# Idle fp16 matmuls between the recurrence's matmuls of an LSTM decoder

### What is the reference?

```python
def step(carry, xw):
    h, c = carry
    z = xw + h @ U
    i, f, g, o = jnp.split(z, 4, axis=-1)
    i = jax.nn.sigmoid(i)
    f = jax.nn.sigmoid(f)
    g = jnp.tanh(g)
    o = jax.nn.sigmoid(o)
    c = f * c + i * g
    h = o * jnp.tanh(c)
    return ((h, c), h)
...
h_fwd = _lstm(x @ Wf + bf, Uf, reverse=False)
h_bwd = _lstm(x @ Wb + bb, Ub, reverse=True)
latent = jnp.concatenate([h_fwd, h_bwd], axis=-1)
rep = jnp.broadcast_to(latent[:, None, :], (x.shape[0], x.shape[1], 2 * H))
dec = _lstm(rep @ Wd + bd, Ud, return_sequences=True)
return dec @ Wo + bo
```

### What does the change do?

`busy(n)` issues n matmuls with `ident16` as weights, 384 columns of fp16 from the decoder's weights as moving data, and columns 128 to 511 of the PSUM bank `p_small` as target; nobody reads the result and nobody waits for it. Six of them stand ahead of the decoder, two behind the recurrence of every step, and two between the seeds and the recurrence of each step whose slot has no matmul of the feed-forward layer (all steps of the first chunk; slots 0, 4, 5, 10, 14 and 15 of the others). The centred activations of the feed-forward layer move from `p_small` to `p_x1`.

```diff
@@ -719,7 +719,7 @@
                 elif u == 2:
                     pe.wait_ge(S["h2"], k + 1)
-                    mm(p_small[:, 0:CC], Bc("center"), h2[:, :]).then_inc(S["fcen"], 1)
+                    mm(p_x1[:, 0:CC], Bc("center"), h2[:, :]).then_inc(S["fcen"], 1)
...
@@ -743,14 +743,24 @@
+            MLP_SLOTS = (1, 2, 3, 6, 7, 8, 9, 11, 12, 13)
+
+            def busy(n):
+
+                for _ in range(n):
+                    mm(p_small[:, 128:512], ident16[:, :], Ua[:, 1024:1408])
+
             def dec_body(k, behind, extra={}):
                 for u in range(CH_T):
                     seed(lambda part: zcs[part][:, :], k * CH_T + (T + u))
                     if behind:
                         mlp(u, k - 1)
+                    if not behind or u not in MLP_SLOTS:
+                        busy(2)
                     if u in extra:
                         extra[u]()
                     recur(0, 2, k * CH_T + (T + u))
+                    busy(2)
...
@@ -762,6 +772,7 @@
+            busy(6)
             dec_body(0, False)
             with pe.Fori(1, CHUNKS - 1) as k:
                 dec_body(k, True)
@@ -915,8 +926,8 @@
                 if u == 1:
                     act.wait_ge(S["fcen"], k + 1)
-                    act.activation(sq[:, :], p_small[0:D, 0:CC], ACT.Square).then_inc(S["fsq"], 1)
-                    act.copy(cen[:, :], p_small[0:D, 0:CC]).then_inc(S["cenc"], 1)
+                    act.activation(sq[:, :], p_x1[0:D, 0:CC], ACT.Square).then_inc(S["fsq"], 1)
+                    act.copy(cen[:, :], p_x1[0:D, 0:CC]).then_inc(S["cenc"], 1)
```

### What does the profiler show before the change?

One profiled execution on the slowest core, in us unless ns is written; L12 is line 12 of the kernel. 1 busy time (PEld: TensorE's weight loads), 2 busy tenths in 40 slices (PEclk: granted clock), 3 DMA queues, 4 the chain that ended last, 5 costly groups with the idle time before them and its releaser, 6 DMA issues.

```text
span 737.6 us, 32558 instructions
## 1 busy us (share of the span) xinstructions
PE 599.0 (81%) x11870; PEld 517.2 (70%) x11870; DVE 501.9 (68%) x3749; ACT 315.6 (43%) x1954; POOL 78.7 (11%) x251
## 2 busy tenths in 40 slices
PE   6996879999999999999997566776776777677763
PEld 5765669999999999999986455555565555555542
DVE  5774777778777777777776556665665666566664
ACT  2675445555555555555554233333333333333330
POOL 7755000000000000000000010011011011101101
PEclk9998555555555555555555555555555555555555
DMA  8990000000000000000000000000000000000000
GB/s 320 398 371 1 3 3 4 2 0 0 0 0 0 0 0 0 0 0 0 0 2 3 2 1 1 0 0 0 0 0 0 0 0 0 0 0 0 1 1 22
DMA packets 5458, 20.97 MB, mean 28 GB/s; under 512 B 2593, under 2 KB 2595, under 8 KB 3238
## 3 DMA queue, kind: packets, MB, share of 16 engines
q1 hardware_dynamic: 3846, 19.64, 7.0%
q0 software_dynamic: 768, 0.53, 0.2%
q10 hardware_dynamic: 800, 0.20, 0.1%
HBM read 19.98 MB, written 0.39 MB: 28 GB/s over the span
## 4 chain that ended last, share of the span: by engine, by line
issue 85%; PE 6%; POOL 5%; DVE 2%; DMA 1%; POOLq 1%; ACT 1%; SPq 0%; DVEq 0%
POOL rt L452 2%; PE p_b L464 1%; PE p_a L464 1%; PE zA L464 1%; POOL ru L452 1%; PE p_x L464 1%; DMA X<-xg 1%; POOL rstd L452 1%; PE zB L464 1%; DVE qsum L953 1%; POOLq L451 1%; PE p_x L512 0%; DVE beats L1262 0%; PE p_small L464 0%; ACT qk L791 0%
## 5 line engine op out<-in xcount | busy, mean ns | idle before, releaser
L901 ACT ACTIVATE p_x<-G 128x8 f32<-128x8 f32 x576 | 103.8, 180 | 218.7 <-DVE G L1139 218.7
L1152 DVE TENSOR_TENSOR ha<-osc,p_x 128x8 f16<-128x8 f32 x576 | 93.7, 163 | 94.0 <-ACT p_x L901 93.9
L1133 DVE SCALAR_TENSOR_TENSOR prod<-G 128x16 f32<-128x16 f32 x576 | 101.1, 176 | 80.3 <-ACT G L896 77.8
L464 PE MATMUL zA<-ha,Ua 128*128 128x8 f16 x1152 | 113.2, 174 | 50.1 <-DVE ha L1152 45.7
L464 PEld LDWEIGHTS zA<-ha,Ua 128*128 128x128 f16 x1152 | 81.0, 104 | 83.2 <-DVE ha L1152 73.8
L896 ACT ACTIVATE G<-zA 128x24 f32<-128x24 f32 x384 | 73.2, 191 | 128.8 <-PE zA L464 127.2
L464 PE MATMUL zA<-ha,Ul 128*128 128x8 f16 x1152 | 105.6, 168 | 0.0
L1139 DVE SCALAR_TENSOR_TENSOR G<-prod 128x8 f32<-128x8 f32 x576 | 95.9, 166 | 6.6
L1145 DVE TENSOR_SCALAR osc<-G 128x8 f32<-128x8 f32 x576 | 94.8, 165 | 0.0
L464 PE MATMUL zA<-hb,Ua 128*128 128x8 f16 x1152 | 92.6, 174 | 0.6 <-DVE hb L1158 0.2
L464 PEld LDWEIGHTS zA<-ha,Ul 128*128 128x128 f16 x1152 | 85.4, 108 | 0.0
(11 more groups left out here) (255 smaller groups left out, 1818.9 us busy)
## 6 DMA issues: line engine op xcount, KB each, us to landing
X<-xg SPq DMA_DIRECT2D x8, 1024.0 KB
XT<-xt SPq DMA_DIRECT2D x8, 1024.0 KB, 12.4
ca<-packa SPq DMA_DIRECT2D x1, 1024.0 KB, 17.2
ca<-packa SPq DMA_DIRECT2D x1, 978.5 KB, 16.3
ca<-packa SPq DMA_DIRECT2D x1, 264.5 KB, 2.9
emb<-table,hidx POOLq DMA_INDIRECT x16
out<-fin SPq DMA_DIRECT2D x2, 96.0 KB, 1.9
out<-fin ACTq DMA_DIRECT2D x2, 96.0 KB, 1.9
```

What stands on the lines that cost most here:

```text
L464: return pe.matmul(o, l, r, start=start, stop=stop, skip_group_check=True)
L901: act.activation(tc[d], G[d][:, 1 - par, 0, :], ACT.Tanh, scale=0.5).then_inc(L["tanhc"][d], 1)
L1133: v.scalar_tensor_tensor(prod[d][:, :, :], G[d][:, par, 2:4, :], 1.0, G[d][:, par, 0:2, :], ALU.add, ALU.mult).then_inc(L["prod"][d], 1)
L1152: v.tensor_tensor(ha[d][:, :], osc[d][:, :], tc[d], ALU.mult).then_inc(L["ha"][d], 1)
```

### What were the times without the change?

| What | Value |
|---|---|
| time, median of 3 (lowest to highest) | 739.43 us (739.21 to 739.71) |
| the profiled execution's own time | 739.52 us |
| its span | 737.6 us |
| TensorE matmul (PE) busy | 599.0 us, 81% |
| TensorE weight load (PEld) busy | 517.2 us, 70% |
| VectorE (DVE) busy | 501.9 us, 68% |
| ScalarE (ACT) busy | 315.6 us, 43% |
| mean granted clock of TensorE | 0.546 of full speed |

### What happened to the run time?

The kernel now needs 1.2% more time.

The changed kernel took 748.83 us (median of 4 runs, 748.46 to 750.06) against 739.53 us: 1.0125 times as long, 95% interval 1.0113 to 1.0136. It is 9.3 us slower, and the time lies above the range of the prediction.

The account below looks back on a forecast made before the run. The prediction took the decoder as bound by one chain through TensorE, ScalarE and VectorE, 1.62 us a step; 0.045 us saved in each of 192 steps, 9 us, from 739.53 us gave 731 us, range 719 to 746 us.

Parts of the forecast that it names:

- Likeliest case, the clock holds for most of the decoder: Decoder: idle matmuls nearly fill the step at 1.2 GHz, so the clock rises and mostly holds; 731 us.
- a clock that stays low, falls back or swings: Decoder: staying at or falling back to 1.2 GHz gives 755 us (15%); swinging between levels gives about 743 us (15%).
- a stretch of the image tokens with 3.66 of 4 us busy: Sign that the clock follows activity: mean 0.65 there, against 0.50 with 1.27 of 4 us busy.
- Full clock is worth 0.045 us a step, 9 us: Last matmuls before ScalarE, 0.28 us on the chain: 2.4 GHz saves 0.045 us a step, times 192 steps, 9 us.
- Swinging between levels would give about 743 us: Decoder: the clock swings between levels instead of holding; about 743 us, chance 15%.
- The idle matmuls cost nothing at full clock: TensorE's two holes per decoder step, roughly 0.3 and 0.6 us: at 2.4 GHz the idle matmuls fit and cost nothing.
- A column takes one cycle: Idle matmuls, an assumption: two of them last 0.64 us at 1.2 GHz and 0.32 us at 2.4 GHz.

Follow-up runs that it names:

- run 88: Not a run label: in the profiled run of the changed kernel, 88 of 191 decoder periods ran at 1.2 GHz, mean 1.704 us.

### Why was the prediction wrong?

The change lets TensorE run idle matmuls of 384 columns in the two holes of each decoder step, so that the clock gate grants the full clock. The prediction was 731 us; it measured 748.83 us against 739.53.

The main cause of the slowdown: the clock does not hold, and at half the clock two idle matmuls (0.64 us of columns, 0.80 us from first start to last end) outlast the hole of 0.34 us in which they stand, between the matmuls of the recurrence and the seeds of the next step, so that the seeds and then the recurrence of the next step queue behind them. In the profiled run 88 of 191 decoder periods ran at 1.2 GHz and took 1.704 us on average where the kernel before takes 1.627, which is 6.8 us. With one idle matmul in each place the clock stayed at 1.2 GHz, the mean period was 1.627 us and the kernel took 742.03 us, 2.0 us above the kernel before, all of it at the start of the decoder. With two in every place, also in the steps with feed-forward work, the clock was 2.4 GHz throughout 186 of 191 periods and the kernel took 741.14 us against 740.06 for the kernel before in the same series. The matmuls cost where they do not fit, and not by themselves; none of the variants was faster than the kernel before.

- *Likeliest case, the clock holds for most of the decoder*: wrong, and this is the step that failed first. It held in the first chunk of 16 steps, where each step has four idle matmuls, and swung from the moment that ten of sixteen steps had two; the mean over the decoder was 0.70 of 2.4 GHz. The prediction had seen the danger, that a faster TensorE streams for a smaller part of a step, and gave it too little weight: 30% for a clock that stays low, falls back or swings. It had expected the clock to rise because a stretch of the image tokens with 3.66 of 4 us busy had a mean of 0.65. The same trace spoke against the recorded busy time as a sign of the clock: in the encoder of the kernel before, from 200 to 300 us, TensorE is busy for 99.23 of 100 us at a clock of 0.50.
- *Full clock is worth 0.045 us a step, 9 us*: mis-sized by almost a factor of three. It measured 0.016 us by the medians (1.620 to 1.604 us), so a clock held throughout could give only 3 us in 191 periods. The wait from the last group of matmuls to ScalarE went from 0.28 to 0.26 us, and the matmuls of 8 columns follow one another about 0.026 us apart at either clock (starts at 424.17, 424.20, 424.22 and 424.25 at full clock; 600.93, 600.96, 600.99 and 601.01 at half). The Trainium skill, "TensorE: Matmul & The Clock Gate", section "Single matmul latency", has (219+N)/1.2 ns cold and (398+N)/2.4 ns warm, which gives an estimate of 20 ns for N = 8; the trace is near it, with 16 ns a step. The prediction quoted this and let a guess stand above it.
- *Swinging between levels would give about 743 us*: the right mechanism, undersized by 6 us. It charged only the second pair, the one behind the seeds, with 0.22 us in 6 of 16 steps, and took the first pair, ahead of the seeds, as free, though its own figures put 0.64 us of idle matmuls into a hole of 0.3 us. At half the clock the steps with both pairs lost 0.087 us by the medians and not 0.22, but the ten of sixteen with a feed-forward matmul in fp32 lost 0.060 us as well: the first pair makes the seeds 0.2 us late, and the fp32 matmul behind them then holds up the recurrence after the state is ready. With only the first pair of each step and the six at the start the kernel took 752.05 us, 12 us above the kernel before, and of the 9.5 us lost in its periods 9.5 lay in those ten steps.
- *The idle matmuls cost nothing at full clock*: right for the usual step, where a step with four takes 1.604 us. It does not hold where other work stands behind them: with two in every place, the step in which eight small matmuls of the selection follow the second pair took 2.01 us at full clock, 1.71 before. The start was left out of the sum: six idle matmuls stand there, at half the clock, where the chain is waiting, and nothing hides them. They cost 1.9 us, and the pair behind the first seeds 0.65 us more. With the six alone the kernel took 741.71 us against 740.06.
- *A column takes one cycle*: right. Pairs of idle matmuls span 0.80 us at 1.2 GHz and 0.48 us at 2.4 GHz, a single one 0.48 us at 1.2 GHz; the second therefore starts 0.32 us after the first, which is 384 columns at 1.2 GHz. The same page of the Trainium skill, section "Back-to-back issue gap", has N/1.2 ns cold and agrees.

The sum by what the two profiles show: 2.6 us at the start of the decoder, 6.0 us in its periods, 0.8 us back behind it, and 1.3 us more before it begins. A difference of this size is there already at the first matmul of the text tokens (67.85 us before, 69.42 us after), ahead of every idle matmul; its cause is open, and executions of the kernel before alone lie between 738.76 and 741.51 us.

### What carries over to other kernels?

Before filling holes with idle matmuls to raise the clock, read what the clock is worth on the chain: here, with matmuls of 8 columns, the whole prize was 16 ns of a 1.62 us step. Size the filler by the slow clock, since that is the one it starts under and falls back to: what doesn't fit at 1.2 GHz turns into a queue in an engine that keeps the order of its program. An operation made late, though off the critical path by itself, must be followed to what stands behind it in the same queue.

### What was not expected of the hardware?

The busy share of matmuls in the profile does not tell the clock. Between 440 and 690 us TensorE is busy for 237.5 of 250 us at a clock of 1.00 with two idle matmuls in every place, and for 236.4 of 250 us at 0.50 with one in each. The ends of the matmuls in these records are modelled. The kernel before already showed it in its encoder (stretch and length, busy us of TensorE, its weight loads, VectorE, ScalarE and GpSimd, granted clock, DMA):

```profile
200.00:300.00 100.00, 99.23 (x2429) 94.36 (x2427) 78.92 (x729) 53.08 (x363) 0.00 (x0) 0.50 0.00 0
```

Three matmuls of the feed-forward layer with fp32 operands and 128 columns, with weights of 128 by 128, 128 by 64 and 64 by 128, stand between late seeds and the recurrence at half the clock, and from the seeds to the recurrence pass 0.72, 0.84 and 0.95 us. In each case the state was ready earlier; why the times differ is not shown.
